# A decoder layer on one core: residuals by identity products, LayerNorm sums on ScalarE, the second half without engine loops

**Profile.** One profiled execution on the slowest core, in us unless ns is written; L12 is line 12 of the kernel. 1 busy time (PEld: TensorE's weight loads), 2 busy tenths in 40 slices (PEclk: granted clock), 3 DMA queues, 4 the chain that ended last, 5 costly groups with the idle time before them and its releaser, 6 DMA issues.

```text
span 2432.9 us, 33921 instructions
## 1 busy us (share of the span) xinstructions
PE 2066.2 (85%) x10944; PEld 1014.4 (42%) x10944; DVE 1701.0 (70%) x2289; ACT 985.0 (40%) x1579; POOL 1050.4 (43%) x1132
## 2 busy tenths in 40 slices
PE   5899999999999999994239888898888898888987
PEld 2333333333333333331015554455554555545554
DVE  8565647475565647552788888898888988988950
ACT  3355445454545455553013333333333333333333
POOL 3232334242433424233354655655656546556521
PEclk9999999999999999997669999999999999999999
DMA  6442424343343424233945656556556556566510
GB/s 206 133 135 91 131 84 147 106 139 118 118 148 117 139 76 145 88 126 119 361 165 202 229 173 222 202 189 227 191 202 232 180 201 225 185 220 215 177 63 27
DMA packets 189290, 392.50 MB, mean 161 GB/s; under 512 B 20948, under 2 KB 82516, under 8 KB 189144
## 3 DMA queue, kind: packets, MB, share of 16 engines
q1 hardware_dynamic: 133848, 189.44, 24.4%
q0 software_dynamic: 55296, 201.35, 23.6%
HBM read 312.86 MB, written 77.59 MB: 160 GB/s over the span
## 4 chain that ended last, share of the span: by engine, by line
DVE 25%; issue 11%; DMA 8%; PE 5%; POOL 3%; SPq 1%; DVEq 0%; ACT 0%; POOLq 0%
DVE bank L1420 8%; DMA nb<-kv_flat,idx_rows 7%; DVE logits L1367 4%; DVE nb L1416 4%; POOL nb L1533 2%; PE bank L1136 2%; DVE nb L1358 2%; PE bank L1117 2%; DMA own<-kv_flat 1%; DVE stats L1454 1%; DVE x L1451 1%; DVE own L1362 1%; DVE bank L1426 1%; DVE stats L1466 1%; PE bank L1084 1%
## 5 line engine op out<-in xcount | busy, mean ns | idle before, releaser
L697 DVE TENSOR_REDUCE neg_max<-rows_ps 128x2 f32<-128x1024 f32 x256 | 312.5, 1221 | 309.0 <-PE rows_ps L492 308.1
L1533 POOL DMA_INDIRECT nb<-kv_flat,idx_rows x384 | 367.6, 957 | 136.0 <-issue 85.0
L1358 DVE TENSOR_TENSOR nb<-nb,bank 128x1024 f32<-128x1024 f32 x192 | 230.6, 1218 | 137.1 <-DMA nb<-kv_flat,idx_rows 108.6
L617 ACT ACTIVATE probsT<-e_ps 128x1024 f32<-128x1024 f32 x256 | 262.0, 1023 | 158.4 <-PE e_ps L520 158.1
L1117 PE MATMUL bank<-x2T_hi,w_hi_sb 128*128 128x256 f16 x1024 | 285.9, 279 | 5.6 <-issue 4.8
L1117 PE MATMUL bank<-x2T_lo,w_hi_sb 128*128 128x256 f16 x1024 | 285.2, 279 | 0.0
L1117 PE MATMUL bank<-x2T_hi,w_lo_sb 128*128 128x256 f16 x1024 | 284.5, 278 | 0.0
L510 PE MATMUL o_ps<-probsT,v_sb 128*33 128x512 f32 x1024 | 272.9, 612 | 6.3 <-ACT oT L614 6.1
L1420 DVE TENSOR_TENSOR bank<-bank,nb 128x512 f32<-128x512 f32 x384 | 268.1, 698 | 13.7
L1561 POOL TENSOR_TENSOR nb<-nb,weights 128x1024 f32<-128x1024 f32 x96 | 182.7, 1917 | 155.6 <-DVE weights L1404 154.9
L1367 DVE TENSOR_REDUCE logits<-nb 128x32 f32<-128x1024 f32 x192 | 229.9, 1211 | 0.0
(11 more groups left out here) (147 smaller groups left out, 3583.2 us busy)
## 6 DMA issues: line engine op xcount, KB each, us to landing
kv_flat<-kv_nat SPq DMA_DIRECT2D x128, 256.0 KB, 3.4
own<-kv_flat SPq DMA_DIRECT2D x32, 512.0 KB
q_stack<-qk_dram SPq DMA_DIRECT2D x96, 128.0 KB, 2.9
k_stack<-qk_dram SPq DMA_DIRECT2D x96, 128.0 KB, 3.2
piece<-in_pieces SPq DMA_DIRECT2D x40, 256.0 KB, 3.0
in_sb<-in_xT SPq DMA_DIRECT2D x8, 1024.0 KB, 6.5
in_sb<-in_ctxT SPq DMA_DIRECT2D x8, 1024.0 KB, 5.8
qk_dram<-hi SPq DMA_DIRECT2D x32, 256.0 KB, 2.2
```

The source lines that it names most:

```text
L617: act.activation(probsT[:, (d - E_LAG) % TT, :, :], e_ps[:], ACT.Exp, scale=1.0 / (Q_UP * K_UP))\
L697: dve.tensor_reduce(neg_max[:, g % 2, at:at + 2], rows_ps[:], AX.X, ALU.max, negate=True).then_inc(max_done, 1)
L1358: dve.tensor_tensor(kk, kk, q.unsqueeze(1).to_broadcast([P, GN, D]), ALU.mult)\
L1533: pool.indirect_dma_start(nb[:, slot(lt, g), k, :], None, kv_flat, bass.IndirectOffsetOnAxis(idx_rows[:, lt, at:at + 1], 0))\
```

**Old kernel.**

| | before |
|---|---|
| median of 3 runs | 2434.88 us (2434.06 to 2438.08) |
| profiled execution, its own time | 2434.74 us |
| its span in the trace | 2432.9 us |
| granted TensorE clock, mean | 0.937 |
| busy PE / DVE / ACT / POOL | 85% / 70% / 40% / 43% |
| DMA, mean over the span | 161 GB/s |

**Task.**

```python
x = _layernorm(x + attn(x, W_qkv, b_qkv))              # RoPE, full softmax, no output projection
x = _layernorm(x + xattn(x, ctx, Wq, Wk, Wv, Wo, bo))  # each token: itself and 12 nodes of a tree
x = _layernorm(x + relu(x @ w1 + b1) @ w2 + b2)        # hidden width 2048

# xattn: K, V = ctx @ Wk.T, ctx @ Wv.T; the tree averages pairs of K, adds pairs of V, up to one node
nk, nv = flatK[:, :, idx_table], flatV[:, :, idx_table]     # 12 nodes of 1023 for every token
w = softmax(concat([Q . K, Q . nk]) * scale)                # 13 logits per token and head
out = (w . concat([V, nv])) @ Wo.T + bo
```

**Change tried.** Three things are altered in the second half. The residuals x1 and x2 are no longer added by VectorE and GpSimd: they are added in PSUM by products with 64 times the identity. The LayerNorm sums are no longer made by VectorE: ScalarE sums while it copies out of PSUM, and squares with the mean subtracted in a second pass. The loops over batches of TensorE, ScalarE, VectorE and GpSimd are written out; that of the DMA queues on SyncE stays. For the products, x1 is now stored as float16 high and low parts, split in the first half by ScalarE and GpSimd, and its transposes are float16. Some places in the MLP chunks move by one.

```diff
-TAIL = 20
+TAIL = 25
+X1_SPLIT = {18: (0,), 19: (1,), 22: (2, 3)}
-OUT_AT, QUERY_AT, EXP_AT, APPLY_AT, X2_AT = (1, 9), (2, 8), (4, 12), (5, 13), (6, 14)
+OUT_AT, QUERY_AT, EXP_AT, X2_AT = (2, 10), (3, 9), (5, 13), (6, 14)
+SUM_AT, SQUARE_AT, APPLY_AT = (3, 11), (4, 12), (5, 13)
+Y_SQUARE_AT, Y_APPLY_AT = 1, 7
...
# first half, ScalarE, then GpSimd, at step d of the next batch; stored in pairs by SyncE
+                            for t in X1_SPLIT.get(d, ()):
+                                act.wait_ge(x1_ready, START + (b - 1) * TT + t + 1)
+                                act.wait_ge(x1_stored, START + (b - 1) * 32 + 16 * (t // 2))
+                                act.activation(x1_parts[:, t % 2, 0, :], xb[:, t, :], ACT.Copy).then_inc(x1_hi_done, 1)
+                                pool.tensor_tensor(x1_parts[:, t % 2, 1, :], xb[:, t, :], x1_parts[:, t % 2, 0, :],
+                                                   ALU.subtract).then_inc(x1_lo_done, 1)
...
# second half, TensorE
                 def turn_query(b, lt):
-                    turn(turn_of(b, lt, "q"), x1_in[:, lt % 2, :])
+                    for k in range(2):
+                        for f in range(KC):
+                            at = (k * KC + f) * P
+                            mm = pe.transpose(TURN16[:, at:at + P], x1_in[:, lt % 2, k, f * P:(f + 1) * P], plus_one[:])
+                    mm.then_inc(turn_ready, 1)
...
                 def project_out(b, lt):
                     pe.wait_ge(turn_copied, START + turn_of(b, lt, "o") + 1)
-                    pe.wait_ge(out_added, START + b * TT + lt)
+                    pe.wait_ge(res_loaded, START + (b * TT + lt) * 16 + 16)
                     pe.matmul(PROJ[:], ones_rows[:], bias_rows[:, 0, :], start=True, stop=False)
+                    for k in range(2):
+                        pe.matmul(PROJ[:], plus_up[:], x1_res[:, k, :], start=False, stop=False)
...
                             pe.matmul(ACC[i][:], ones_rows[:], bias_rows[:, 1, :], start=True, stop=False)
+                            for k in range(KC):
+                                for x_part in (x2T_hi, x2T_lo):
+                                    pe.matmul(ACC[i][:, k * P:(k + 1) * P], x_part[:, k, rows], plus_up[:],
+                                              start=False, stop=False)
...
-                        if more and c == QUERY_AT[0]:
-                            turn_minus_hi(qb, qh * RT, "q")
...
-                with pe.Fori(0, B - 1) as b:
+                for b in range(0, B - 1):
                     mlp(b, 0, True, True)
                     mlp(b, 1, True, True)
...
# ScalarE
+                def x2_sum(b, lt):
+                    n, s = b * TT + lt, lt % 2
+                    act.wait_ge(proj_ready, START + n + 1)
+                    act.activation(x2[:, s, :], PROJ[:], ACT.Copy, scale=1.0 / W_UP, accum_out=sums[:, s:s + 1])\
+                        .then_inc(x2_summed, 1)
+                    act.wait_ge(x2_summed, START + n + 1)
+                    act.activation(neg_mean[:, s:s + 1], sums[:, s:s + 1], ACT.Copy, scale=-1.0 / D)\
+                        .then_inc(x2_centre, 1)
+
+                def x2_square(b, lt):
+                    n, s = b * TT + lt, lt % 2
+                    act.wait_ge(x2_centre, START + n + 1)
+                    act.wait_ge(x2_squared, START + n)
+                    act.activation(squares[:, 0, :], x2[:, s, :], ACT.Square, bias=neg_mean[:, s:s + 1],
+                                   accum_out=sum_squares[:, s:s + 1]).then_inc(x2_squared, 1)
...
                 def copy_acc(b, half):
-                        act.activation(y_sb[:, lt, :], ACC[lt % RT][:], ACT.Copy, scale=1.0 / W_UP)\
-                            .then_inc(acc_copied, 1)
+                        act.activation(y_sb[:, lt, :], ACC[lt % RT][:], ACT.Copy, scale=1.0 / W_UP,
+                                       accum_out=sums[:, s:s + 1]).then_inc(acc_copied, 1)
+                    act.activation(neg_mean[:, 2:4], sums[:, 2:4], ACT.Copy, scale=-1.0 / D).then_inc(y_centre, 1)
+
+                def y_square(b, half):
+                    for lt in tiles(half):
+                        act.activation(squares[:, 1 + lt % RT, :], y_sb[:, lt, :], ACT.Square, bias=neg_mean[:, s:s + 1],
+                                       accum_out=sum_squares[:, s:s + 1]).then_inc(y_squared, 1)
...
# VectorE
                     if not (isinstance(b, int) and b == 0 and lt == 0):
-                        dve.wait_ge(o_copied, START + n)
+                        dve.wait_ge(x2_summed, START + n)
...
-                        if g == 0:
-                            between()
...
-                        if has_last:
-                            x2_sum(*last_tile(b, lt))
...
-                with dve.Fori(1, B - 1) as b:
+                for b in range(1, B - 1):
                     attention(b, 1, True)
                     attention(b + 1, 0, True)
...
# GpSimd: y_adds is gone; y_rstds does two tiles at once; ScalarE's and GpSimd's loops are written out too
-                        if not (early and lt == 0):
-                            x2_rstd_of(*last_tile(b, lt))
                         weight_values(b, lt, POOL_V_GROUPS[:-1])
...
                         if lt % RT == 0 and not early:
-                            y_adds(b - 1, half_)
-                        if lt % RT == 1 and not early:
                             y_rstds(b - 1, half_)
+                        x2_rstd_of(b, lt)
```

More of the change, by code:

```diff
@@ L57 @@
 Q_UP, K_UP = 64.0, 16.0
+Q_MORE = SCALE * Q_UP / K_UP
 W_UP = 64.0
@@ L244, in decoder_layer @@
             attn = sb("attn", [P, TT, D])
+            x1_parts = sb("x1_parts", [P, 2, 2, D], F16)
             stats = sb("stats", [P, 2, 6])
@@ L359, in stack_max, with store_x1 @@
                                      part[:]).then_inc(max_stacked, 16)
[L361 to L366, removed]
+                def store_x1(b, k):
+                    sp.wait_ge(x1_lo_done, START + b * TT + 2 * k + 2)
+                    stand_alone(sp)
+                    sp.dma_start(x1_dram[bass.ds(b, 1), 2 * k * P:(2 * k + 2) * P]
+                                 .rearrange("a (c p) k d -> p (a c) (k d)", p=P),
+                                 x1_parts[:].rearrange("p c k d -> p c (k d)")).then_inc(x1_stored, 16)
                 def iteration(b, first=False, last=False, tail=False):
@@ L375, in iteration @@
                             stack_max(b, d, first, tail)
-                        if d == X1_STORE and not first:
-                            store_x1(b - 1)
+                        if d in X1_STORE and not first:
+                            store_x1(b - 1, X1_STORE.index(d))
                         if tail:
@@ L573, in _ @@
                 act.wait_ge(consts_loaded, START + CONSTS)
+                act.activation(bqk_sb[:, 0:KC], bqk_sb[:, 0:KC], ACT.Copy, scale=Q_MORE).then_inc(bias_scaled, 1)
+                act.wait_ge(bias_scaled, START + 1)
                 for i in range(2 * KC):
@@ L618, in iteration @@
                                 .then_inc(e_done, 1)
+                        if not first:
+                            for t in X1_SPLIT.get(d, ()):
+                                act.wait_ge(x1_ready, START + (b - 1) * TT + t + 1)
+                                act.wait_ge(x1_stored, START + (b - 1) * 32 + 16 * (t // 2))
+                                act.activation(x1_parts[:, t % 2, 0, :], xb[:, t, :], ACT.Copy).then_inc(x1_hi_done, 1)
                         if tail:
@@ L803, in iteration @@
                                     rstd_of(b - 1, t)
+                            for t in X1_SPLIT.get(d, ()):
+                                pool.wait_ge(x1_hi_done, START + (b - 1) * TT + t + 1)
+                                pool.tensor_tensor(x1_parts[:, t % 2, 1, :], xb[:, t, :], x1_parts[:, t % 2, 0, :],
+                                                   ALU.subtract).then_inc(x1_lo_done, 1)
                         if tail:
@@ L855, in decoder_layer @@
             minus_up = sb("minus_up", [P, P], F16)
+            plus_one = sb("plus_one", [P, P], F16)
+            plus_up = sb("plus_up", [P, P], F16)
             bias_in = sb("bias_in", [2, 2, D])
@@ L873, in decoder_layer @@
             o_sb = sb("o_sb", [P, 2, D])
[L874 to L878, removed]
+            x1_in = sb("x1_in", [P, 2, 2, D], F16)
+            x1_res = sb("x1_res", [P, 2, D], F16)
+            actT = sb("actT", [P, 2, 2, KC, P], F16)
+            x2 = sb("x2", [P, 2, D])
+            squares = sb("squares", [P, 1 + RT, D], F16)
             y_sb = sb("y_sb", [P, TT, D])
@@ L883, in decoder_layer @@
             hid_lo = sb("hid_lo", [P, 2, RW], F16)
-            stats = sb("stats2", [P, 4, 6])
-            mean_var = sb("mean_var2", [P, 4, 2])
-            var_eps = sb("var_eps2", [P, 2])
+            sums = sb("sums", [P, 4])
+            neg_mean = sb("neg_mean2", [P, 4])
+            sum_squares = sb("sum_squares", [P, 4])
```

(124 more changed lines are left out.)

103 lines of the change are left out of this document (37 added, 66 removed).

**Effect.** Run time went down by 3.0%.

| | before | after |
|---|---|---|
| median, same chip | 2435.34 us | 2363.89 us (2362.72 to 2364.4) |
| ratio | | 0.9703 (95%: 0.9687 to 0.9719) |
| span of the profiled execution | 2432.9 us | 2360.7 us |
| granted TensorE clock, mean | 0.937 | 0.957 |
| busy PE / DVE / ACT / POOL | 85 / 70 / 40 / 43% | 87 / 68 / 45 / 44% |

The span is 72.2 us shorter. The starts of four VectorE instructions that both programs have divide it: the last division by the softmax sums in the first half's attention, the first instruction of the second half, and the softmax weights of the first and of the 32nd tile.

A forecast was written before the change was run, and what follows sets the result against it. The prediction took the second half's ring of softmax weights, weighting, gathers and scoring to set each tile's period. It summed 53 + 8 + 9 + 2 - 4 = 68 us, less some 3 us for TensorE, to 2370 us, between 2342 and 2400 us.

The forecast's parts named there:

- The ring: Second half: softmax weights, GpSimd's weighting, gathers and scoring of the next tile set a tile's period; four tiles take 149.2 us.
- The x2 term: VectorE between scoring and weights: removed residual, statistics and aggregation of x2, 1.7 us per tile, counted whole, 53 us.
- the y statistics: VectorE after the weights released GpSimd: 0.69 and about 0.33 us per tile removed, a quarter counted, 8 us.
- The term of 9 us: Second half: five VectorE loop ends of about 5 us, counted 1.8 us each because the tile behind had no gather wait.
- The first half was taken to stay as it was: First half: the split of x1 lies beside the stream of scores; only its last batch delays the second half.
- Between the halves 4 us were expected: End of the first half: the last batch of the x1 split delays the second half by about 4 us.
- 2 us were expected to be saved behind the last tile: Kernel end: one addition and one round of statistics leave the chain, ScalarE gets squares; about 2 us saved.
- The allowance of 3 us for TensorE as the slower ring: Second half: some 3 us taken off the gain where TensorE becomes the slower ring.
- The 0.8 us per tile for its added products: TensorE, second half: two wide output-projection and eight narrow MLP products per tile, about 0.8 us against 3.6 us of room.
- The way to the other side: Code without loops: instruction fetching against gathers, 3 us of stalls per tile, costs 90 us, ends about 2460 us; slower 0.06.

**Why the prediction was right, and where it was not.**

The prediction was 2370 us, between 2342 and 2400 us, and 2363.89 us were measured, 71 us less than before. The main cause is the one that was given: work taken off VectorE between scoring and softmax weights. That the sum came so near is luck in part, as misses cancelled. For the stretch from the weights of the first tile to those of the last 53 + 8 + 9 - 3 = 67 us had been counted, and it became 58.9 us shorter; between the halves 10.6 us were lost instead of 4. Against that, the first half, counted as unchanged, gave 18.0 us, and the end 5.9 instead of 2. Without the first half's 18 us the kernel would have taken about 2382 us.

**The ring, the main cause of the gain.** The reason given was that the addition of the residual and the LayerNorm statistics of x2 (the input of the MLP) on VectorE stand in a ring: softmax weights, GpSimd's weighting, gathers, scoring of the next tile. That holds in the main. From the weights of the first tile to those of the last, the second half became 58.9 us shorter, out of 72.2 us of the span. Two idle VectorE instructions put back at that place cost 71% of their length; the same two behind the weights, which release GpSimd, where the statistics of the last LayerNorm (y) had been, cost 21%. Two other things came with the change, and the traces leave them little. TensorE's mean granted clock between 1280 and 2260 us rose from 0.93 to 0.97 (1 is the upper of its two levels, 2.4 GHz), but from the first tile's weights to the last one's VectorE had waited only 0.5 us for TensorE before. GpSimd lost an addition of y of 1.28 us per tile, but before it waited 218.8 us, 7.3 per tile, for VectorE's x2 statistics. Neither was tried apart.

**The x2 term was too large.** What was removed for x2 was counted whole, 53 us. Timeline of VectorE before the change, the x2 instructions of one tile, then the y statistics of two:

```profile
1811.86 0.69 DVE L1451 SCALAR_TENSOR_TENSOR x<-bank,x_res 128x512 f32<-128x512 f32 x1
...
1813.61 2.35 DVE L1358 TENSOR_TENSOR nb<-nb,bank 128x1024 f32<-128x1024 f32 x2
...
1823.73 0.68 DVE L1466 BATCH_NORM_STATS2 stats<-y_sb 128x6 f32<-128x512 f32 x1
...
1825.62 0.70 DVE L1420 TENSOR_TENSOR bank<-bank,nb 128x512 f32<-128x512 f32 x1
```

At 71% the 1.75 us per tile that the removed x2 instructions held up VectorE give 38 us over 31 tiles; at 21%, a rough share, the y statistics, 1.0 us per tile, give 6.5 us, where the prediction had 8. Together that is an estimate of 45 us from the idle instructions. The traces agree: the kernel before with its loops written out took 1141.4 us for this stretch and the changed kernel 1095.2, 46 us less. Part of what was removed came back as waits: VectorE waited for gathers for 95.9 us between 1280 and 2380 us of the trace before, and for 120.5 us between 1280 and 2310 us after.

**The loops.** The term of 9 us, 1.8 us for each of five loop ends because the 5 us stall stands in place of a gather wait, was right for the kernel before: written out alone, its loops saved 9.4 us. As a gain of writing out, in this change, it failed. With loops put back into the changed kernel it took 2357.25 us, 0.9685 of the kernel before against 0.9703 without loops, and no loop end of VectorE stalled any more. With 24 semaphore instructions more per pass stalls of 4.0 to 5.1 us were back. So the removal of VectorE's work had already done away with the stall, and the two parts of the change share that gain: from the first tile's weights to the last one's, the removal with the loops kept saved 63 us (1154.1 to 1091.0), more than the 58.9 us of the whole change there. Whether the length of the loop's pass or its place in the program decides on the stall stays open. The Trainium skill ("Runtime: NRT & Kernel Launch", Instruction fetch mechanics) says that a taken branch to a page of the program that is not in the engine's window stalls until it is fetched; a stall of 4.0 to 5.1 us that came and went with the contents of the pass agrees with it, and the fetch itself was not measured here.

**The first half was taken to stay as it was, and became 18 us shorter.** This is the step that failed outright. In the kernel before, VectorE's rotary addition of two SBUF tiles took 4.46 us instead of 0.69 in step 21, because GpSimd's 4.53 us subtraction of two SBUF tiles had begun 0.63 us earlier; the row maxima behind it, and TensorE, waited. The added splitting of x1 on GpSimd moved that subtraction away by chance. With the split that it belongs to moved four steps in the kernel before, and nothing else changed, the addition took 0.69 us and the kernel 2410.85 us instead of 2431.88. So a quarter of the gain has nothing to do with the purpose of the change and could be had without it. The prediction had put this term at nothing because the split of x1 lies beside the stream of scores; what it missed is that the split shifts what GpSimd does next. The Trainium skill ("SBUF — State Buffer", Who interferes with whom) says that a VectorE instruction with two SBUF inputs contends with a GpSimd instruction that reads SBUF, and that the later one is held up until the first is done; the traces agree, as the addition ended 0.56 us behind the subtraction.

**Between the halves 4 us were expected, and 10.6 us were paid.** 8.6 us of it come before the second half's first instruction. x1 is split in two buffers, so the third tile waits for the store of the first two. Timeline of the changed kernel at the end of the first half:

```profile
1112.59 1.36 DVE L704 TENSOR_SCALAR xb<-xb,mean_var,rstd 128x512 f32<-128x512 f32 x1 [0.76 <-POOL rstd L806]
...
1117.96 1.15 ACT L633 ACTIVATE x_parts<-xb 128x512 f16<-128x512 f32 x2 [6.86 <-DMA x_dram<-x_parts]
1118.66 2.26 POOL L821 TENSOR_TENSOR x_parts<-xb,x_parts 128x512 f16<-128x512 f32 x2 [3.70 <-ACT x_parts L633]
...
1124.44 0.17 DVE L1528 MEMSET ones_rows<- 2x128 f16 x1 [10.49 <-PEq L214]
```

From the last normalisation of x1 to the second half 11.85 us pass; in the kernel before it was 3.3 us. The wait for the store and the second split lie in between. That this is the whole of the 8.6 us is read from the trace and was not tried apart.

**The end and TensorE.** 2 us were expected to be saved behind the last tile, and it was 5.9. That the output projection now comes one MLP chunk later, so that TensorE has one chunk less left when the last attention output arrives, would explain it; it was only argued. The allowance of 3 us for TensorE as the slower ring was not needed: it still waits 66.6 us for attention outputs. The 0.8 us per tile for its added products had no row behind it; after the change the two wide ones of a tile take 0.60 us of busy time and the eight narrow ones up to 1.1 us.

**The way to the other side**, stalls of 3 us per tile of the code without loops, did not come: in the second half of the changed kernel VectorE's list of waits names only DMA, TensorE, ScalarE and itself. A small price is there all the same. Nine accumulations of VectorE in a row take 6.84 us without its loop and 6.56 us in it, and its idle time before accumulations, from the first tile's weights to the last one's, is 24.0 us in the changed kernel and 13.9 us with the loops put back.

**What to carry to other kernels.**

Price work that is taken off an engine by where it stands in the ring, and not by its length: here a microsecond ahead of the softmax weights, which release the gathers, was worth 0.7, behind them some 0.2. Look for instructions of one line that are several times as long as their neighbours; on VectorE, here, they marked a collision with GpSimd that one schedule number removed, and that added work removed by chance at one step and brought at another (two steps on, beside a subtraction of x1, the addition takes 1.53 us after the change). Do not add up the gains of two parts of a change that may remove the same stall: one run with one part undone tells.

**What the runs showed of the hardware.**

- A VectorE addition of two float32 SBUF tiles, 0.69 us alone, took 4.46 us beside a GpSimd subtraction that read SBUF and had started first.
- A loop end of VectorE came with 4.5 to 5.1 us of idle time in one kernel and 4.0 to 5.1 us in another, and with none in one whose pass had fewer instructions.
- Six semaphore instructions in VectorE's stream left it idle for about 0.40 us.
- Nine VectorE accumulations of 128x512 float32 in a row took 6.56 us in a hardware loop and 6.84 us in the same code written out.
- A ScalarE copy out of PSUM with a sum took 0.60 us as without it, and 0.20 us more for reading the accumulator; a square pass over 512 float32 columns took 0.71 us.
